# A vision tower on eight cores: orders of its own for the first image, other accumulation banks, first loads in thirds

**Profiler page.** How to read it: one execution, slowest core, us unless ns; L and a number is a source line. 1 busy time by engine, 2 the same in 40 slices (tenths; PEclk the granted TensorE clock), 3 DMA queues, 4 the chain that set the end, 5 groups by cost and what they waited for, 6 DMA issues and landing times.

```text
span 509.2 us, 9995 instructions; the slowest of 8 cores (502.1 to 509.2 us)
## 1 busy us (share of the span) xinstructions
PE 463.7 (91%) x3858; PEld 434.9 (85%) x3858; DVE 331.7 (65%) x880; ACT 233.0 (46%) x584; POOL 90.7 (18%) x110
## 2 busy tenths in 40 slices
PE   5956699999999999999988889699999999999997
PEld 5946579898999989999877888689999898899997
DVE  2574468887888878798785466957547657742421
ACT  1253236577775777757777345133333232334000
POOL 1320011320414204141041001341010110200000
PEclk8895869999999999999989999899999999999999
DMA  8510000070431404012059212399999999979211
GB/s 204 162 48 2 1 1 1 17 252 2 123 145 29 148 1 147 30 48 80 1 160 332 70 31 73 103 312 306 295 304 286 290 293 293 268 242 265 83 49 36
DMA packets 20039, 70.43 MB, mean 138 GB/s; under 512 B 2392, under 2 KB 12744, under 8 KB 15800
## 3 DMA queue, kind: packets, MB, share of 16 engines
q1 hardware_dynamic: 19032, 68.57, 44.4%
q10 hardware_dynamic: 960, 1.22, 1.0%
HBM read 51.08 MB, written 6.08 MB: 112 GB/s over the span
## 4 chain that ended last, share of the span: by engine, by line
PE 78%; DVE 10%; issue 5%; ACT 2%; DMA 2%; POOL 2%; DVEq 0%; POOLq 0%; ACTq 0%
PE ps L1273 11%; PE ps L1367 8%; PE ps L1241 8%; PE ps L724 8%; PE ps L392 7%; PE ps L785 7%; PE ps L1254 4%; PE ps L469 4%; PE ps L505 3%; PE ps L422 3%; PE ps L759 2%; PE ps L433 2%; PE ps L455 2%; PE ps L1223 2%; PE ps L490 2%
## 5 line engine op out<-in xcount | busy, mean ns | idle before, releaser
L1285 ACT ACTIVATE hid<-ps,b1T 128x128 f32<-128x128 f32 x192 | 53.0, 375 | 95.9 <-PE ps L1273 52.6
L1273 PE MATMUL ps<-wbuf,hid 128*128 128x192 f32 x384 | 66.3, 330 | 0.0
L1273 PEld LDWEIGHTS ps<-wbuf,hid 128*128 128x128 f32 x384 | 63.3, 193 | 0.2 <-ACT hid L1285 0.2
L546 ACT ACTIVATE S<-S,mn 99x99 f32<-99x99 f32 x192 | 61.8, 411 | 1.3 <-DVE mn L640 1.3
L1241 PE MATMUL ps<-xs,wbuf 128*128 128x128 f32 x384 | 50.1, 280 | 4.1 <-issue 4.0
L1241 PEld LDWEIGHTS ps<-xs,wbuf 128*128 128x128 f32 x384 | 45.8, 191 | 7.6 <-issue 5.7
L785 PE MATMUL ps<-xn,E 99*128 99x193 f32 x256 | 47.7, 329 | 1.9 <-ACT E L819 1.2
L724 PE MATMUL ps<-xn2T,phiT 96*128 96x198 f32 x256 | 46.7, 338 | 1.9 <-ACT xn2T L513 1.9
L1333 DVE COPY ys<-ps 128x384 f32<-128x384 f32 x32 | 17.9, 558 | 46.5 <-DMA ein<-ys 32.8
L1093 POOL TENSOR_TENSOR Td<-LT,tok_bc 128x396 f32<-128x396 f32 x32 | 33.2, 1065 | 76.2 <-ACT tok_bc L805 76.2
L724 PEld LDWEIGHTS ps<-xn2T,phiT 96*128 96x128 f32 x256 | 43.2, 192 | 2.9 <-ACT xn2T L513 2.3
(11 more groups left out here) (120 smaller groups left out, 791.9 us busy)
## 6 DMA issues: line engine op xcount, KB each, us to landing
wbuf<-in_w SPq DMA_DIRECT2D x32, 1152.0 KB, 10.8
ein<-xs SPq DMA_DIRECT2D x32, 192.0 KB, 2.8
wbuf<-in_xT SPq DMA_DIRECT2D x8, 594.0 KB, 6.2
combine_scratch<-Td SPq DMA_DIRECT2D x6, 792.0 KB, 4.6
CT_all<-combine_scratch SPq DMA_DIRECT2D x6, 792.0 KB, 8.0
ein<-ys SPq DMA_DIRECT2D x24, 193.0 KB, 8.6
cys<-ys SPq DMA_DIRECT2D x8, 193.0 KB, 8.0
out<-h_all SPq DMA_DIRECT2D x8, 148.5 KB
```

Source lines behind the costliest of these rows:

```text
L546: p = act.activation(s, s, ACT.Exp, bias=mn[:, t, n:n + 1], scale=-1.0)
L1273: mm = pe.matmul(ps[:, out_bank(p), u * EMB:(u + 1) * EMB], hid[p % 2][:, u, c, :], ew2[p % NW][:, u, c, :], start=(c == 0), stop=(c == HC ...
L1285: g = act.activation(hid[p % 2][:, u, m, :], ps[:, hidden_bank(p, u), m * 128:(m + 1) * 128], ACT.Gelu, bias=b1T[:, m, 2 * p + u:2 * p + u ...
```

**Old kernel.**

| | us |
|---|---|
| median of 3 runs (lowest to highest) | 510.92 (510.61 to 512.18) |
| the profiled execution, its own time | 510.98 |
| its span, slowest core (all cores: 502.1 to 509.2) | 509.2 |
| TensorE busy in the span | 463.7 (91%) |
| VectorE busy | 331.7 (65%) |
| ScalarE busy | 233.0 (46%) |
| GpSimd busy | 90.7 (18%) |
| chain that ended last: share of TensorE / VectorE | 78% / 10% |

**Reference program.**

```python
def reference(x, cls_tok, tok_W, tok_b, ..., phi, ln_g, ln_b, w1, b1, w2, b2):
    h = patches(x) @ tok_W.T + tok_b                  # 196 patches of 768, EMB = 192
    h = concat(cls_tok, concat(cls_token, h) + pos)   # 198 tokens
    # attention, 12 heads of 16, causal
    q, k, v = heads(layernorm(h) @ W_attn + b_attn)
    h = h + softmax(causal(q @ k.T / 4)) @ v @ W_proj + b_proj
    # soft mixture of 64 experts, 16 slots each
    z = layernorm(h)
    phi_n = phi * rsqrt(sum(phi ** 2, axis=0) + 1e-6)
    logits = z . phi_n
    D = softmax(logits, over tokens)
    C = softmax(logits, over all slots)
    Xs = D-weighted sums of z
    Ys = gelu((layernorm(Xs) * ln_g + ln_b) @ w1 + b1) @ w2 + b2      # per expert
    return h + C @ Ys
```

**Change tried.**

- The first loads of the patches (`xT[0]`) and of the embedding's weights (`WT`) are made in three parts each, with a semaphore for each third; the first image's embedding (`first_embed`) waits for a third at a time and puts its two halves in banks 4 and 5. The filler ahead of it has 14 products instead of 10.
- Turn -1 and turn 0 have orders of their own on TensorE, ScalarE and VectorE. In turn -1 the squares of phi and their sums come behind the turn of `xn1` and the spreading of q and k. In turn 0 image 1's add and LayerNorm statistics come ahead of the first softmax, its normalisation and the scaling of phi behind the third; TensorE turns the first probabilities ahead of `xn1` of image 1; ScalarE copies v and `xn1T` between the first two copies of turned probabilities, and does the third exponentials behind the second copy.
- Image 0's weighing uses banks 6 and 7 and its projection bank 6; image 1's scores no longer wait for image 0's residual add.
- The fillers of these turns stand in a table, with other counts and places.

```diff
--- before.py
+++ after.py
@@ -53,6 +53,7 @@
     PAIRS = NX // 2
     NW = 6
     OWN = 4
+    CHUNKS = 3
     QUARTERS = 4
     REST = EMB - 128
     YW = EMB + 1
@@ -183,7 +184,7 @@
 
         w_loaded = [sem(f"w_loaded{u}") for u in range(NW)]
         x_loaded = [sem(f"x_loaded{u}") for u in range(2)]
-        WT_loaded = sem("WT_loaded")
+        first_loaded = [sem(f"first_loaded{c}") for c in range(CHUNKS)]
         pos_loaded = sem("pos_loaded")
         wqk_loaded = sem("wqk_loaded")
         wv_loaded = sem("wv_loaded")
@@ -215,8 +216,12 @@
 
             eng.dma_start(wbuf[p % NW][:, 0:2 * WIDE], w12_in[p]).then_inc(w_loaded[p % NW], 16)
 
+        def chunk(c):
+            return slice(c * KC // CHUNKS, (c + 1) * KC // CHUNKS)
+
         def setup_sp(sp):
-            load_x(sp, 0)
+            for c in range(CHUNKS):
+                sp.dma_start(xT[0][:, chunk(c), :], xT_in[0, :, chunk(c), :]).then_inc(first_loaded[c], 16)
             sp.dma_start(posb[:, :, :], pos_in).then_inc(pos_loaded, 16)
             sp.dma_start(wqk[:, :, :, :], Wqk_in).then_inc(wqk_loaded, 16)
             sp.dma_start(phiT[:, :, :, :], phiT_in).then_inc(phi_loaded, 16)
@@ -224,7 +229,8 @@
             sp.dma_start(wproj[:, :, :], W_proj).then_inc(wproj_loaded, 16)
 
         def setup_act(act):
-            act.dma_start(WT[:, :, :], WT_in).then_inc(WT_loaded, 16)
+            for c in range(CHUNKS):
+                act.dma_start(WT[:, chunk(c), :], WT_in[:, chunk(c), :]).then_inc(first_loaded[c], 16)
             act.dma_start(posadd, tok_in).then_inc(pos_loaded, 16)
             act.dma_start(wv[:, :, :], Wv_in).then_inc(wv_loaded, 16)
             act.dma_start(bproj[:, :], b_proj).then_inc(bproj_loaded, 16)
@@ -254,6 +260,7 @@
 
         def setup_dve(dve):
             dve.memset(ps[:, 0:5, 192:512], 1.0).then_inc(ps_set, 1)
+            dve.memset(ps[:, 6:8, 192:448], 1.0).then_inc(ps_set, 1)
             dve.memset(vaug[:, :, :, :], 1.0)
             dve.memset(xn1T[FC:FC + 1, 0, :], 1.0)
             dve.memset(xn2_all[:, :, EMB:], 1.0).then_inc(dve_set, 1)
@@ -369,7 +376,12 @@
 
         def weigh_bank(i, j):
 
+            if i == 0:
+                return 6 + j // 2
             return 3 if j < 2 else 0 if i == LAST else 4
+
+        def proj_bank(i):
+            return 6 if i == 0 else 3
 
         def keep_busy(pe, bank, times):
 
@@ -378,13 +390,25 @@
 
         class pe_att:
             @staticmethod
+            def first_embed(pe):
+
+                pe.wait_ge(ps_set, 1)
+                for c in range(CHUNKS):
+                    pe.wait_ge(first_loaded[c], 32)
+                    ks = chunk(c)
+                    for t in range(2):
+                        for k in range(ks.start, ks.stop):
+                            mm = pe.matmul(ps[0:TT, 4 + t, 0:EMB], xT[0][:, k, t * TT:(t + 1) * TT], WT[:, k, :],
+                                           start=(k == 0), stop=(k == KC - 1))
+                mm.then_inc(Z_ready, 1)
+
+            @staticmethod
             def embed(pe, i, t):
 
                 if t == 0:
-                    if i == 0:
-                        pe.wait_ge(ps_set, 1)
-                        pe.wait_ge(WT_loaded, 16)
-                    pe.wait_ge(x_loaded[i % 2], (i // 2 + 1) * 16)
+                    if i == 1:
+                        pe.wait_ge(ps_set, 2)
+                    pe.wait_ge(x_loaded[i % 2], (i + 1) // 2 * 16)
                     if i >= 2:
 
                         pe.wait_ge(v_copied, i)
@@ -444,7 +468,8 @@
                     pe.wait_ge(k_split, i + 1)
 
                     wait_past(pe, PT_copied, i * GROUPS)
-                    wait_past(pe, h2_ready, i)
+                    if i >= 2:
+                        pe.wait_ge(h2_ready, i)
                 else:
 
                     pe.wait_ge(S_masked, (i * GROUPS + j) * 2)
@@ -480,7 +505,7 @@
                 if part == 0:
 
                     wait_past(pe, LT_copied, 4 * i)
-                elif i < LAST:
+                elif 0 < i < LAST:
 
                     pe.wait_ge(qk_spread, embedded)
                     wait_past(pe, E_ready, 2 * i - 1)
@@ -502,7 +527,7 @@
                 pe.wait_ge(onT_ready, 2 * (i + 1))
                 for t in range(2):
                     for j in range(GROUPS):
-                        mm = pe.matmul(ps[0:TT, 3, t * EMB:(t + 1) * EMB], onT[:, j, t * TT:(t + 1) * TT],
+                        mm = pe.matmul(ps[0:TT, proj_bank(i), t * EMB:(t + 1) * EMB], onT[:, j, t * TT:(t + 1) * TT],
                                        wproj[:, j, :], start=(j == 0), stop=(j == GROUPS - 1))
                 mm.then_inc(proj_ready, 1)
 
@@ -576,8 +601,10 @@
                 wait_past(dve, hb_ready, i)
                 if i == 0:
                     dve.wait_ge(posb_ready, 1)
-                dve.tensor_tensor(h[:, :, :], ps[0:TT, embed_bank(i), 0:2 * EMB].rearrange("p (t e) -> p t e", t=2),
-                                  posb[0:TT, :, :], ALU.add).then_inc(h_ready, 1)
+                z = ps[0:TT, 4:6, 0:EMB]
+                if i >= 1:
+                    z = ps[0:TT, embed_bank(i), 0:2 * EMB].rearrange("p (t e) -> p t e", t=2)
+                dve.tensor_tensor(h[:, :, :], z, posb[0:TT, :, :], ALU.add).then_inc(h_ready, 1)
                 layernorm_stats(dve, i, h, st1, mv1, h_ready, st1_ready, mv1_ready)
 
             @staticmethod
@@ -673,7 +700,8 @@
 
                 dve.wait_ge(proj_ready, i + 1)
                 dve.wait_ge(hb_ready, i + 1)
-                dve.tensor_tensor(h2_all[:, i, :, :], ps[0:TT, 3, 0:2 * EMB].rearrange("p (t e) -> p t e", t=2),
+                dve.tensor_tensor(h2_all[:, i, :, :],
+                                  ps[0:TT, proj_bank(i), 0:2 * EMB].rearrange("p (t e) -> p t e", t=2),
                                   hb[:, :, :], ALU.add).then_inc(h2_ready, 1)
                 layernorm_stats(dve, i, h2_all[:, i, :, :], st2, mv2, h2_ready, st2_ready, mv2_ready)
 
@@ -924,6 +952,14 @@
         DVE_ORDER = ["a.s0", "n.x3", "m.norm2", "a.s1", "e.embed", "a.s2", "e.norm1", "m.slot0", "m.slot1", "m.slot2",
                      "m.shift1", "e.spread0", "m.shift2", "e.spread1", "m.tokpart", "a.weigh0", "m.tokmax", "a.weigh1",
                      "m.x0", "e.k", "a.proj", "m.x1", "m.x2"]
+        PE_EARLY = ["e.turn1", "e.q0", "e.q1", "e.q2"]
+        ACT_EARLY = ["e.turn1", "e.squares", "e.qk"]
+        DVE_EARLY = ["e.embed", "e.norm1", "e.spread0", "e.spread1", "e.squares", "e.k"]
+        PE_FIRST = ["e.embed0", "e.embed1", "a.s0", "a.v", "a.s1", "a.s2", "a.p0", "e.turn1", "a.p1", "e.q0", "e.q1",
+                    "a.w0", "e.q2", "a.p2", "a.w1", "a.proj"]
+        ACT_FIRST = ["a.s0", "a.s1", "a.p0", "a.v", "e.turn1", "a.p1", "a.s2", "a.p2", "e.qk", "e.v"]
+        DVE_FIRST = ["e.embed", "a.s0", "a.s1", "a.s2", "e.norm1", "e.phi", "a.weigh0", "e.spread0", "e.spread1",
+                     "a.weigh1", "e.k", "a.proj"]
         PE_LAST = ["a.s0", "a.v", "n.x3", "a.s1", "m.turn2", "a.s2", "m.l0", "a.p0", "m.l1", "a.p1", "m.l2",
                    "m.l3", "a.p2", "a.w0", "a.w1", "m.dturn", "m.x0", "m.x1", "a.proj", "m.x2", "m.x3", "z.turn2",
                    "z.l0", "z.l1", "m.tokmax", "z.d0", "z.l2", "z.x0", "z.d1", "m.spread", "z.l3", "z.x1", "z.d2",
@@ -935,6 +971,10 @@
                     "m.shift2", "a.weigh0", "a.weigh1", "m.x0", "m.x1", "a.proj", "m.x2", "z.norm2", "m.x3",
                     "m.tokpart", "z.c0", "z.c1", "m.tokmax", "z.c2", "z.x0", "z.c3", "z.x1"]
 
+        FILLED_EARLY = {(-1, "e.turn1"): (7, 12), (-1, "e.q0"): (7, 4), (0, "e.embed0"): (7, 3), (0, "a.s1"): (7, 5),
+                        (0, "a.s2"): (7, 8), (0, "a.p0"): (7, 8), (0, "e.turn1"): (7, 4), (0, "a.p2"): (7, 3),
+                        (0, "a.w1"): (7, 4), (0, "a.proj"): (0, 7)}
+
         def run_pe(pe, i, parts, order=PE_ORDER):
             for s in order:
                 if s[0] == "z":
@@ -946,23 +986,14 @@
                 if s[0] not in parts:
                     continue
 
-                if s == "e.turn1" and i == -1:
-                    keep_busy(pe, 7, 15)
-                if s == "e.q0" and i == -1:
-                    keep_busy(pe, 7, 4)
-
-                if s == "a.s0" and i == 0:
-
-                    pe_att.embed(pe, 1, 0)
-                    pe_att.embed(pe, 1, 1)
-                    keep_busy(pe, 7, 6)
-                if s == "a.p1" and i == 0:
-                    keep_busy(pe, 7, 6)
-                if s == "a.p2" and i == 0:
-                    keep_busy(pe, 7, 8)
+                if i == -1 and s == "e.turn1":
+                    pe_att.first_embed(pe)
+                    pe.wait_ge(ps_set, 2)
+                if (i, s) in FILLED_EARLY:
+                    bank, times = FILLED_EARLY[i, s]
+                    keep_busy(pe, bank, times)
                 if s in ("e.embed0", "e.embed1"):
-                    if i != 0:
-                        pe_att.embed(pe, i + 1, int(s[7]))
```

(30 more changed lines are left out.)

**After the run.** Faster: a run takes 3.3% less time than it did.

| | before | after |
|---|---|---|
| median (lowest to highest) of 4 runs each, us | 511.55 (510.61 to 513.68) | 496.04 (491.25 to 498.11) |
| ratio, 95% interval | | 0.967 (0.9631 to 0.9709) |
| span of the profiled execution, slowest core | 509.2 | 496.3 |
| mean granted clock of TensorE, by core | 0.959 to 0.968 | 0.976 to 0.993 |
| TensorE busy in the span | 91% | 94% |

The two medians alone stand in a ratio of 0.970. The ratios are of executions in the faster of two states that programs on all 8 cores show here; the median given for the kernel with fillers in the last turn takes in a slow one of 539.37 us.

A forecast was written before the change was run, and what follows sets the result against it. Before 80 us TensorE waits for single hand-overs, and its start of image 1 sets the end. Gains of 4.0 + 2.7 + 9.0 = 15.7 us take 510.9 to 495.2 us, range 492.0 to 501.0.

The forecast's parts named there:

- The end moves with the moment when TensorE starts image 1: From 80 us on TensorE is busy without long waits, so an earlier start of image 1 moves the kernel's end.
- the later turns pass it on: Turns behind image 1's start, whose waits are short, pass on the whole 15.7 us gained before them.
- a term of the prediction that bought nothing: End of turn 0: image 1's scores no longer wait for the residual add, 0.6 us less.
- The first loads: Start to image 0's scores: embedding in thirds overlaps its loads, ending at 12.3 instead of 16.5; scores 4.0 us sooner.
- The phi sums: Turn -1, VectorE: 2.3 us of sums ahead of the key split, up to 1.6 us later, mostly hidden behind image 1's embedding.
- The softmaxes: Turn 0: phi's scaling (2.3 us) moves behind them, image 1's add runs under the scores (0.4); last reduction 2.7 us sooner.
- The end of turn 0: From 42.9 to 66.4, turns, copies, weighing and projection: new order shortens the chain, 9.0 us gained.
- the walk: Stepping through the new order from 42.9 to 66.4 gave 14 us for these 23.5.
- the discount: End of turn 0: 9.0 us counted, not 9.5, as an allowance for fillers that come late.
- The projection: End of turn 0: about 2.1 us instead of 4.1 if the clock stays up, having been granted 0.50.
- The other side: First loads land some 4 us later, q/k and copies wait and give back 12; end 512 or later; slower 0.02.

**Why the prediction was right, and where its steps missed.**

The kernel went from 511.55 to 496.04 us (ratio 0.967, 0.9631 to 0.9709), and 495.2 had been forecast. That the total came within 1 us is partly luck: image 1 began 17.6 us earlier where 15.7 had been counted, and 3.8 us of it did not reach TensorE's last product.

**Main cause.** TensorE starts image 1 at 47.3 us instead of 64.9 because the new orders of the three engines take hand-overs out of image 0's turn, and because TensorE no longer falls to half its clock in it. Orders (with the other banks and the loads in thirds) and fillers were crossed; us at fixed points, medians of the 8 cores:

| orders, banks, thirds | fillers | image 0's scores | image 1's scores | second image's projection | kernel's time |
|---|---|---|---|---|---|
| old | old | 28.3 | 64.9 | 91.6 | 511.55 |
| old | more (clock 1.00 from 10 to 70 us) | 26.6 | 58.5 | 85.2 | 506.52 |
| new | old | 23.9 | 51.6 | 81.4 | 501.23 |
| new | new | 23.9 | 47.3 | 74.8 | 496.04 |

At the second image's projection the two add up: 10.2 us by the new orders alone, 6.4 by the fillers alone, 16.8 together. (At image 1's scores the two seem to overlap by 2.0 us, as 13.2 + 6.4 - 17.6 shows; with the old fillers the low clock ran on into image 1's turn and cost the rest there.) So the orders are the larger cause, three fifths, and the clock the smaller, two fifths.

Of the first part, the thirds are worth 1.7 us (loads whole, all else as changed) and the scaling of phi 2.3 (put back between the softmaxes, on cores that kept their clock). TensorE's and ScalarE's old step order in the second half of the turn, put back alone, cost 7.4 us (502.4 us in all), but with half clock as a part of it: on the core with the least of that it was 5.9, so the order itself is worth less. What the other banks give was not tried by itself.

**"The end moves with the moment when TensorE starts image 1": right in kind.** A later turn takes 31.3 us in both kernels. But **"the later turns pass it on" missed**: of 17.6 us, 13.8 were left at TensorE's last product.

The first 0.8 us is gone by the second image's projection, and it is a term of the prediction that bought nothing. Image 1's scores no longer wait for image 0's residual add, which was counted as 0.6 us. But VectorE still does that add and its statistics ahead of masking these scores. At full clock, in the old orders with more fillers and then in the changed kernel (core 0, core 7):

```profile
57.78 0.56 DVE L676 TENSOR_TENSOR h_all<-ps,hb 99x384 f32<-99x384 f32 x1 [0.92 <-PE ps L505]
...
59.19 0.54 DVE L630 SCALAR_TENSOR_TENSOR S<-ps,mask 99x396 f32<-99x396 f32 x1
```

```profile
47.32 0.56 DVE L703 TENSOR_TENSOR h_all<-ps,hb 99x384 f32<-99x384 f32 x1 [0.92 <-PE ps L530]
...
48.74 0.54 DVE L657 SCALAR_TENSOR_TENSOR S<-ps,mask 99x396 f32<-99x396 f32 x1
```

The masking begins 1.4 us behind the add in both. The scores start 0.8 us sooner against the add, and the second projection comes no sooner against it (27.5 us behind it in both).

Another 1.1 is lost in the last turn (16.9 us were there at the projection ahead of the last, 15.8 at the last). TensorE waits three times there (0.46, 0.76 and 1.27 us) and then is granted 0.50 for 3.4 to 13.7 us, depending on the core. The same waits and the same fall are in the kernel before; there it lasted 3.4 to 10.2 us. With 2, 3 and 6 filler products in these waits the kernel took 491.25 us and the clock stayed up there on every core. So what the fall costs is shown; that it costs more in the changed kernel is not. Its median from one projection to the other is 33.1 us, but four more kernels with this very last turn and other first turns had 29.6 to 32.2, and the old one had 31.9 and, with more fillers at the start, 33.0. The same holds for the other 2.0 us, of which 0.6 were lost up to the experts' second products and 1.4 behind: from there to the last product's end it was 191.8 us before, 193.2 after, and 189.1 to 192.7 in the six other kernels. Their cause stays open.

**The first loads: the size was right, the reason in the main wrong.** 4.0 us had been forecast, as the overlap of the embedding with the loads; 4.4 were measured at image 0's scores. The runs take the 4.4 apart. More fillers in the old kernel, so that the embedding ran at full clock (4.06 to 4.11 us instead of 4.11 to 7.06, depending on the core), began image 0's scores 1.7 us earlier. The changed kernel with its loads whole began them 1.0 earlier still; this is the new order and placing of fillers behind the embedding. The thirds gave the last 1.7. On the slowest core the embedding began at 7.6, when the longer filler ended, and ran its 24 instructions in 4.06 us without waiting for a third; before it had begun at 9.52 and taken 7.04 us, at a mean granted clock of 0.58. The prediction had left the clock out of this term: it let the embedding wait for the last third and priced its last eight instructions at a third of the slow time. It had also not seen that the position table, landing at 11.17 and made ready until 11.76, becomes the next thing that the add waits for: the embedding's end at 11.68 is 0.1 us ahead of it, so quicker patches alone would bring nothing more. The phi sums held up the splitting of q and k as forecast: it began at 22.16, 1.5 us behind the end of ScalarE's copy of q at 20.69. This was mostly hidden by image 1's embedding, which ended at 23.4; TensorE then waited 0.41 us.

The Trainium skill, TensorE: Matmul & The Clock Gate, Part 1, says that the half rate is the state at rest and that activity lifts it. The traces agree: the first 28 filler instructions took 5.73 us and 24 of the same later 2.84, and the same 24 instructions of the embedding took 7.04 us behind a wait of 3.5 us and 4.06 us behind an unbroken filler. In the last turn the granted clock is 0.50 or 1.00 in every half microsecond but those in which it changes.

**The softmaxes: right.** 2.7 us had been forecast for taking the scaling of phi out from between them and starting image 1's add under the scores. From image 0's scores to the last reduction's end it was 12.96 us before and 9.8 after, 3.2 less. The clock has no part in it: at full clock the old order took 12.95. With the scaling put back alone, the way from image 0's scores to image 1's took 2.3 us more on the two cores that kept their clock, which is what the scaling takes, and image 1's scores came 3.9 us later in the median, since the clock fell on the six others. The other 0.9 was not taken apart.

**The end of turn 0: the walk was right, the discount and the reason for half of it wrong.** The new order was walked through at 14 us for this stretch, and from the last reduction to image 1's scores it takes 13.6 (33.61 to 47.21, slowest core) where 24.1 were needed before. 9.0 us had been counted, from 42.9 on, 0.6 behind the reduction's end; 10.5 came on the cores shown. The old order at full clock needs 18.95. So half of this term is clock (5.2) and half order (5.3), and 0.8 of the order's half is the start ahead of the residual add that was not passed on. The projection went from 4.14 to 2.18 us, as forecast, at a granted clock of 1.00 instead of 0.50. The prediction gave the clock these 2.0 us and no more in this stretch. It also read them from the slowest core: on core 2 of the same execution the projection had taken 2.16 us before too, and the whole way from image 0's scores to image 1's was 35.0 to 38.0 us from core to core.

**The other side.** Loads landing 4 us late, and q/k and copies waiting for one another, were the strongest case for no gain. Neither came: the add began at 11.86 instead of 16.58, and the stretch with the q/k products and copies got 10.5 us shorter. The position table landed at 11.2, half a microsecond later than before.

**What to carry to other kernels.**

In a ramp-up where one item goes through all engines, the full turns' order is the wrong one: walk each engine's list and put first what the next engine waits for, and fill waits with work of the next item. Price TensorE's work there at the clock granted in that stretch and ask whether the change keeps it busy; the clock was about two fifths of this gain, and 11 filler products in three waits of 0.5 to 1.3 us took another 4.8 us off by the medians, 3.5 by the ratios. An engine that starts sooner gains nothing where the next one is still held: image 1's scores began 0.8 us sooner against the residual add, and the projection behind them no sooner. When a gain at the start is to be passed on, compare the traces at fixed points down to the end, since a later stretch whose clock hangs on short waits can eat some of it.

**What the runs showed of the hardware that was not expected.**

- Short waits in a row can cost the clock. In the last turn three waits of 0.46, 0.76 and 1.27 us, with TensorE busy for 0.68 us between 240.0 and 242.5, were followed by a granted clock of 0.50 for 13.7 us on the slowest core and three others, while the same program on other cores of the same run was at 0.50 for 10.2 us (two) or 3.4 us (two). This stretch differs by up to 4.7 us from core to core (29.6 to 34.3 us between the last two projections), beside a spread of 10.7 us between the cores' spans.
- While the clock is down, the work behind it is continuous and still does not lift it at once: TensorE was busy 13.56 of 14 us at 0.52 between 242 and 256 us.
- A wait need not cost it, and the longer one need not be the one that does: with the first loads whole, 2.65 us ahead of the embedding left the clock at 1.00 on one core, while behind 1.89 us on another of the same run it was 0.50 from 10.5 us on, for 3.4 us.
- A single read of the total hides such things. Putting phi's scaling back cost 3.9 us at image 1's scores, and the time (497.0 us) was not told apart from the changed kernel's 496.04.
